# The gathers of an attention's max phase: a two-block buffer with copied indices, or a six-block ring written out in full

## Time and profile before

| what | before |
| --- | --- |
| time, median of 3 | 15416.36 us |
| the profiled execution's span | 15460.3 us |
| max phase: first gather to last product | 11377.7 to 13555.1 us |
| GpSimd there (11400 to 13540): gathers, x1160 | 1107.7 us busy, 975.1 us idle before them |
| VectorE there: largest along rows, x290 | 664.6 us busy, 6.1 us idle before |
| VectorE there: diagonals, x579 | 372.6 us busy |
| VectorE there: fold into `best`, x1160 | 191.7 us busy, 192.5 us idle before |
| VectorE there: keep rows, x289 | 58.4 us busy, 685.9 us idle before, on the gathers |
| TensorE there: products, x2320 | 1357.3 us busy, 783.3 us idle before, on ScalarE's diagonals |
| granted TensorE clock there | 0.8 of full speed |

### The profile page before, as it was taken

The page is one execution under the profiler, slowest core; times in us unless marked ns, Lnnn a source line. Parts: engine busy times, 40 slices in busy tenths (PEclk is TensorE's granted clock), DMA queues, the critical chain, the costliest instruction groups (busy, mean ns, idle before and its releaser), DMA issues. The chain is left out here.

```text
span 15460.3 us, 230158 instructions
## 1 busy us (share of the span) xinstructions
PE 11253.5 (73%) x45932; PEld 7209.3 (47%) x45933; DVE 9064.3 (59%) x28884; ACT 6013.0 (39%) x15907; POOL 4834.8 (31%) x6006
## 2 busy tenths in 40 slices
PE   5666666655767877678767877678656666699989
PEld 3333233323434754357433664347422222289989
DVE  6999999987545455454544445454445555544432
ACT  2665556654200321013200232003246666666633
POOL 0000000001554545455455545555235555500000
PEclk8888888988856997589866999579768888855599
DMA  1000000001333233322433233332200000100000
GB/s 36 1 1 2 1 1 1 1 2 30 116 95 77 70 91 111 87 76 69 107 106 85 70 75 116 99 77 70 52 9 7 7 7 7 7 1 0 0 20 9
DMA packets 473744, 694.65 MB, mean 45 GB/s; under 512 B 120949, under 2 KB 355765, under 8 KB 473527
## 3 DMA queue, kind: packets, MB, share of 16 engines
q0 software_dynamic: 211200, 488.71, 13.2%
q1 hardware_dynamic: 262326, 204.02, 4.2%
HBM read 601.84 MB, written 90.50 MB: 45 GB/s over the span
## 5 line engine op out<-in xcount | busy, mean ns | idle before, releaser
L611 POOL DMA_INDIRECT gnn_rows<-hn_d,gnn_numbers x3616 | 3458.3, 956 | 3309.5 <-issue 3304.9
L620 PE MATMUL psG<-gnn_rows,gnn_onehot 128*128 128x256 f32 x7232 | 2987.7, 524 | 1523.1 <-DMA gnn_rows<-hn_d,gnn_numbers 1425.8
L627 DVE TENSOR_TENSOR Y<-Y,psG 128x256 f32 x3616 | 1524.0, 421 | 2564.1 <-PE psG L620 2014.4
L620 PEld LDWEIGHTS psG<-gnn_rows,gnn_onehot 128*128 128x128 f32 x7232 | 1416.3, 235 | 2957.2 <-DMA gnn_rows<-hn_d,gnn_numbers 2329.7
L1455 PE MATMUL psM<-gat_diag,gat_onehot 128*128 128x512 f32 x2352 | 1378.0, 741 | 815.8 <-ACT gat_diag L1469 815.7
L572 PE MATMUL psL<-gnn_R,gnn_L 128*128 128x452 f16 x6448 | 1306.3, 357 | 337.2 <-ACT gnn_L L559 304.3
L1443 POOL DMA_INDIRECT gat_rows<-tab_d,gat_numbers x1176 | 1123.7, 955 | 986.9 <-issue 986.9
L608 POOL COPY gnn_numbers<-gnn_src 128x4 int32 x904 | 192.3, 213 | 3904.4 <-issue 3592.6
L1455 PEld LDWEIGHTS psM<-gat_diag,gat_onehot 128*128 128x128 f32 x2352 | 532.8, 238 | 1660.3 <-DVE gat_diag L1483 950.8
L1469 ACT ACTIVATE gat_diag<-ident,nil,gat_rows 128x128 f32<-128x128 f32 x2352 | 937.8, 480 | 654.9 <-DMA gat_rows<-tab_d,gat_numbers 654.5
L535 DVE TENSOR_SCALAR gnn_R<-chunk_no,chunk_of 128x452 f16<-128x452 f16 x3224 | 1099.0, 416 | 0.0
(11 more groups left out here) (290 smaller groups left out, 18307.2 us busy)
## 6 DMA issues: line engine op xcount, KB each, us to landing
gnn_rows<-hn_d,gnn_numbers POOLq DMA_INDIRECT x3616, 2.8
k_d<-KV SPq DMA_DIRECT2D x196, 128.0 KB
v_d<-KV SPq DMA_DIRECT2D x196, 128.0 KB
q_d<-QT SPq DMA_DIRECT2D x196, 128.0 KB, 1.8
KIN<-k_d SPq DMA_DIRECT2D x196, 128.0 KB, 2.3
VIN<-v_d SPq DMA_DIRECT2D x196, 128.0 KB, 2.9
QIN<-q_d SPq DMA_DIRECT2D x196, 128.0 KB, 2.3
gat_rows<-tab_d,gat_numbers POOLq DMA_INDIRECT x1176, 2.4
```

Of the source, the lines that this page charges most:

```text
L611: self.nc.gpsimd.indirect_dma_start(out=self.rows[:, i, :], out_offset=None, in_=self.rows_d, in_offset=bass.IndirectOffsetOnAxis(ap=self. ...
L620: last = self.nc.tensor.matmul(psG[:, i, :], self.onehot[:, i, :], self.rows[:, i, :], start=True, stop=True)
L627: self.nc.vector.tensor_tensor(Y[:, t, :], Y[:, t, :], psG[:, UB * b + s, :], ALU.add)
```

```diff
--- before.py
+++ after.py
@@ -54,6 +54,8 @@
 WITH_SIX = sum(len(x) for x in BESIDE)
 WITH_LAYER = 3 * (T - 1) + WITH_SIX * (T - 1) // SIX
 MIXED = LAYERS * WITH_LAYER
+
+GAT_RING = 6
 
 GH, NE = 4, 4
 EF = 512
@@ -1407,10 +1409,9 @@
 
 
         with ExitStack() as own2:
-            numbers = e.sb("gat_numbers", [P, 2, UB], i32, own2)
             oh = e.sb("gat_onehot", [P, 2, UB, P], f32, own2)
             off = e.sb("gat_distance", [P, 2, UB, P], f32, own2)
-            rows = e.sb("gat_rows", [P, 2, UB, TAB], f32, own2)
+            rows = e.sb("gat_rows", [P, GAT_RING, UB, TAB], f32, own2)
             diag = e.sb("gat_diag", [P, 2, UB, GH, P], f32, own2)
             most = e.sb("gat_most", [P, UB, GH], f32, own2)
             psM = e.pb("psM", [P, 2, UB, GH * P], own2)
@@ -1418,14 +1419,16 @@
             nil = e.sb("nil", [P, 1], f32, own2)
             rest_diag_ready = e.sem("gat_rest_diag_ready")
             row_in, node_ready, oh_ready, diag_ready, masked = e.sem("gat_row_in"), e.sem("gat_node_ready"), e.sem("gat_oh_ready"), e.sem("gat_diag_ready"), e.sem("gat_masked")
-            gathered = [e.sem(f"gat_gathered{i}") for i in range(2 * UB)]
+            gathered = [e.sem(f"gat_gathered{i}") for i in range(GAT_RING)]
+            assert BLOCKS % GAT_RING == 0 and GAT_RING % 2 == 0
 
             def blocks(eng, step):
 
-                with eng.Fori(0, BLOCKS // 2 - 1) as j:
-                    step(j * 2 + 1, 1, j, True)
-                    step(j * 2 + 2, 0, j + 1, True)
-                step(BLOCKS - 1, 1, BLOCKS // 2 - 1, False)
+                for r in range(GAT_RING):
+                    step(r, r, 0)
+                with eng.Fori(1, BLOCKS // GAT_RING) as j:
+                    for r in range(GAT_RING):
+                        step(j * GAT_RING + r, r, j)
 
             with nc.Block() as block:
                 @block.sync
@@ -1434,20 +1437,19 @@
 
                 @block.gpsimd
                 def _(pool):
-                    def step(q, b, j, more):
-                        hold(pool, diag_ready, q + 1)
-                        hold(pool, rest_diag_ready, q + 1)
-                        nc.gpsimd.tensor_copy(numbers[:, b, :], e.gat_src[:, bass.ds(q * UB, UB)])
-                        pool.drain()
+                    for q in range(BLOCKS):
+                        r = q % GAT_RING
+                        if q >= GAT_RING:
+                            pool.wait_ge(diag_ready, q - GAT_RING + 3)
+                            pool.wait_ge(rest_diag_ready, q - GAT_RING + 3)
                         for s in range(UB):
-                            nc.gpsimd.indirect_dma_start(out=rows[:, b, s, :], out_offset=None, in_=e.tab_d,
-                                                         in_offset=bass.IndirectOffsetOnAxis(ap=numbers[:, b, s:s + 1], axis=0)).then_inc(gathered[b * UB + s], 16)
-                    step(0, 0, 0, True)
-                    blocks(pool, step)
+                            nc.gpsimd.indirect_dma_start(out=rows[:, r, s, :], out_offset=None, in_=e.tab_d,
+                                                         in_offset=bass.IndirectOffsetOnAxis(ap=e.gat_src[:, q * UB + s:q * UB + s + 1], axis=0)).then_inc(gathered[r], 16)
 
                 @block.tensor
                 def _(pe):
-                    def step(q, b, j, more):
+                    def step(q, r, j):
+                        b = r % 2
                         pe.wait_ge(oh_ready, q + 1)
                         pe.wait_ge(diag_ready, q + 3)
                         pe.wait_ge(rest_diag_ready, q + 3)
@@ -1455,33 +1457,32 @@
                             last = nc.tensor.matmul(psM[:, b, s, :], oh[:, b, s, :], diag[:, b, s, :, :].rearrange("p h n -> p (h n)"), start=True, stop=True)
                         last.then_inc(masked, 1)
                     pe.sem_inc(masked, 2)
-                    step(0, 0, 0, True)
                     blocks(pe, step)
 
                 @block.scalar
                 def _(act):
-                    def step(q, b, j, more):
+                    def step(q, r, j):
+                        b = r % 2
                         hold(act, masked, q + 1)
                         onehots(act, oh[:, b, :, :], off[:, b, :, :], q).then_inc(oh_ready, 1)
+                        hold(act, gathered[r], j * (16 * UB) + 16 * UB)
                         for s in range(BY_DVE, UB):
-                            hold(act, gathered[b * UB + s], j * 16 + 16)
                             for h in range(GH):
-                                last = S.activation(diag[:, b, s, h, :], ident[:, :], ACT.Identity, bias=nil[:, :], scale=rows[:, b, s, HE + GH + h:HE + GH + h + 1])
+                                last = S.activation(diag[:, b, s, h, :], ident[:, :], ACT.Identity, bias=nil[:, :], scale=rows[:, r, s, HE + GH + h:HE + GH + h + 1])
                         last.then_inc(rest_diag_ready, 1)
                     act.sem_inc(rest_diag_ready, 2)
                     hold(act, node_ready, 1)
-                    step(0, 0, 0, True)
                     blocks(act, step)
 
                 @block.vector
                 def _(v):
-                    def spread(q, b, j):
-                        for s in range(UB):
-                            hold(v, gathered[b * UB + s], j * 16 + 16)
-                        V.tensor_copy(rows_all[:, bass.ds(q * UB, UB), :], rows[:, b, :, 0:MSG])
+                    def spread(q, r, j):
+                        b = r % 2
+                        hold(v, gathered[r], j * (16 * UB) + 16 * UB)
+                        V.tensor_copy(rows_all[:, bass.ds(q * UB, UB), :], rows[:, r, :, 0:MSG])
                         for s in range(BY_DVE):
                             last = V.tensor_tensor(diag[:, b, s, :, :], ident[:, :].unsqueeze(1).to_broadcast([P, GH, P]),
-                                                   rows[:, b, s, HE + GH:TAB].unsqueeze(2).to_broadcast([P, GH, P]), ALU.mult)
+                                                   rows[:, r, s, HE + GH:TAB].unsqueeze(2).to_broadcast([P, GH, P]), ALU.mult)
                         last.then_inc(diag_ready, 1)
 
                     def largest(q, b):
@@ -1493,14 +1494,14 @@
                             V.tensor_tensor(best[:, t, :], best[:, t, :], most[:, s, :], ALU.max)
                             v.drain()
 
-                    def step(q, b, j, more):
-                        spread(q, b, j)
-                        largest(q - 1, 1 - b)
+                    def step(q, r, j):
+                        spread(q, r, j)
+                        if not (isinstance(q, int) and q == 0):
+                            largest(q - 1, 1 - r % 2)
                     v.sem_inc(diag_ready, 2)
                     V.memset(nil[:, :], 0.0)
                     V.tensor_copy(node[:, :], e.gat_node[:, :]).then_inc(node_ready, 1)
                     hold(v, row_in, 16)
-                    spread(0, 0, 0)
                     blocks(v, step)
                     largest(BLOCKS - 1, 1)
 
```

## The result

The changed kernel takes 14843.03 us (median of 4 runs, 14837.78 to 14845.97), the kernel before 15416.5 us beside it: a ratio of 0.9629, with 0.9615 to 0.9642 as the 95% interval, or 573 us less. The profiled execution's span is 14844.2 us. Its max phase lasts from 11349.8 us (first gather) to 12946.5 us (start of the last product): 1596.7 us or 5.43 us a block, where it was 2177.4 us or 7.41 us. So the whole difference lies in this phase. The two profiled spans differ by 35 us more than that, 27.9 us ahead of the phase and 7.5 us behind it, in stages that the change doesn't touch; the medians don't show those 35 us.

A forecast was written before the change was run, and what follows sets the result against it. GpSimd bounds the max phase before; afterwards ScalarE and VectorE at 5.35 us a block, with a fifth at TensorE's 6.8 us, give 5.64 us, 1658 us in all, 519 us less: 14,880 us, range 14,760 to 15,040 us.

The forecast's parts named there:

- a drain on GpSimd: Max phase: GpSimd sets the pace at 7.15 us a block, 2.24 us idle before the first gather; removing copy and drain helps.
- a cost of GpSimd itself: Max phase, GpSimd's block: the 2.24 us before the first gather is not a wait for a buffer's release.
- The six-block ring takes the latency off the path: Max phase: six buffers let GpSimd run ahead, so a gather's latency leaves the path; no separate size given.
- GpSimd falls to 5.0 to 5.1 us a block: Max phase: without copy and drain GpSimd needs 4 x (0.95 + 0.30) = 5.0 us a block, perhaps 5.1 with waits.
- The next engine ends the gain at 5.35 us: Max phase: ScalarE at 5.2 and VectorE at 5.1 us a block limit the gain; 5.35 us with waits.
- the clock: Max phase, TensorE: a fifth of blocks at the lower clock take 6.8 us, the others 5.35, giving 5.64 us a block.
- The direction of the clock: Max phase, TensorE: denser work keeps the clock up more often; about a third of blocks low before, a fifth after.
- The strongest way to end slower: Max phase: 1176 written-out gathers come late, 1.3 us before each, 9.0 us a block, about 15,885 us; slower at all: 0.03.

## Why the prediction was right

**The main cause: a drain on GpSimd.** The prediction read from the timeline that GpSimd paced the max phase, at 7.15 us a block, and that 2.24 us of it stood idle between the index copy and the first gather, behind a drain. With the drain put back into the changed kernel and nothing else, the kernel took 15405.28 us against 14843.03 us: 562 of the 573 us come back. With an index copy put back without a drain it took 14844.55 us. So what the change gained is the drain, and the fixed index columns matter because with them no copy, and so no drain, stands before the gathers. The 2.24 us were a common gap, but some are over 3 us and the average is 2.5 us; so a block took 7.41 us and not 7.15.

**It was read as a cost of GpSimd itself and not as a wait for a buffer.** It was no wait for a buffer, and that could be told beforehand from the index copy, which began as soon as the last gather's issue ended although the release of a buffer stood in front of it. With the gathers written out but two blocks of rows as before, the kernel took 14909.7 us: 506 us of the gain without the deeper ring. But it was no fixed cost of GpSimd either. The drain lasts until the gathers before it have landed: the next gather starts 0.63 to 0.67 us behind VectorE's start on their rows in over nine of ten blocks, and that start comes anywhere from 2.4 to 4.1 us behind the last gather's.

**The six-block ring takes the latency off the path, it said.** That was credited to the wrong part of the change. Most of the latency was on the path through the drain and left with it. The ring was worth 67 us together with the longer loop turn, of which the loop turn makes some 29 by an estimate from VectorE's idle time. Behind the drain, where GpSimd itself was the slowest, the difference is 10 us (15405.28 against 15415.65 us), which isn't clear of noise. The Trainium skill's DMA: Bandwidth & Descriptors, under "Anatomy of one DMA — SWDGE (gpsimd) path", gives some 2 us of fixed time to a DMA issued from GpSimd, most of it until the data is confirmed; the trace agrees with the size, at 2.4 us from issue to landing before and after, and doesn't show how it divides. That time is the same, only hidden now.

**GpSimd falls to 5.0 to 5.1 us a block, it said.** A gather now takes 0.980 us with 0.30 us before it, 4 x 1.28 = 5.1 us, and GpSimd waits for VectorE at the end of the ring.

**The next engine ends the gain at 5.35 us, it said, ScalarE at 5.2 and VectorE at 5.1 us.** The order was the other way: VectorE's blocks are 5.41 us apart on average, ScalarE needs 1453.9 / 281 = 5.17 us. The sum for VectorE left out 0.37 us a block (105.3 us over 282 blocks) that pass before it begins the next one. With its folds left out the kernel took 62 us less, and then ScalarE was busy 97% of the time and GpSimd had no more than 21 us in 1480 to spare. As a bound, 5.35 us was near enough.

**The term that was mis-sized: the clock.** The prediction took a fifth of the blocks at the lower of TensorE's two levels, 6.8 us each in place of 5.35, which adds 0.29 us a block: 5.64 us, and 1658 us for the phase. Measured were 5.43 us and 1596.7 us. For one thing the share was smaller. The granted clock rose from 0.83 to 0.86 in the stretches before to 0.95 to 0.97 after. With levels of 0.5 and 1 (0.50 from 13760 to 13960 us before, 1.00 from 12214 to 12223 us after), 0.96 is a share of (1 - 0.96) / 0.5 = 8% of the time at the lower level, and 0.85 before was 30%. With 8% of the blocks the same sum gives 0.08 x 6.8 + 0.92 x 5.35 = 5.47 us. For another, a slow product hardly reached the path: VectorE, which set the pace, waited for products for 9.2 us in 281 blocks, 0.03 us a block. The forecast of 14,880 us came as near as it did in part by luck, since the clock's term was too large and VectorE's 5.35 us too small.

The direction of the clock was argued rightly: TensorE's idle time ahead of a block's products fell from 783.3 / 290 = 2.7 us to 427.5 / 281 = 1.5 us on average, and with the drain back, and the pauses with it, the clock was 0.86 again. The Trainium skill's TensorE: Matmul & The Clock Gate, under "Loop structure matters more than you think", says that the loop nest settles whether the matmuls stay at the higher clock; the trace agrees, with the same products at 0.86 or 0.96 as their spacing changed. The trace before, whose blocks come some 7.4 us apart throughout the phase, doesn't give the size of the effect.

**The strongest way to end slower, code that comes late because it runs once, didn't come about.** 977 of the 1141 gathers from 11380 to 12900 us stood behind an issue gap of 0.3 us on average (300.4 us in all), as in the loop; the others waited for VectorE or ScalarE.

## What to carry to other kernels

When an engine stands idle at one fixed place of every turn and the profile names no other engine for it, look in the source for a drain there and in the sequencer's records for its length. Here it cost 2.5 us on average in each of 294 turns, a wait for the last gathers to land, and giving the gathers an address that needs no copy removed it. The graph layer's own gathers still stand behind a copy and a drain in the changed kernel, 904 times; what that is worth there was not measured.

Deepen a ring only when the engine that fills it has time left: behind the slowest engine it was worth 10 us, not clear of noise, and after the repair 67 us together with the longer loop turn. Then price the next two engines before planning more: after this change three engines need 5.1 to 5.4 us a block, and 1.3 us taken off one of them gave only 62 us over 294 blocks.

## What the runs showed of the hardware that was not expected

A drain on GpSimd behind indirect DMAs is far longer than the copy it guards (0.2 us): 4.8 us in the sequencer by the median, over 2 us of it after the last gather's issue has ended. It is not the copy that it waits for, since with the drain put back alone, without a copy, the gap was 2.6 us on average. By its timing it is the landing of the gathers: in the kernel before and in the one with the drain alone, the next gather follows VectorE's start on the landed rows by 0.63 to 0.67 us in over nine of ten blocks, while that start itself comes from 2.4 to 4.1 us behind the last gather's. The runs don't show what signal ends the drain.

A copy of indices between gathers took 0.195 us on average in the kernel before and 0.403 us in the changed kernel with a copy, but no drain, put back (three columns in place of four, a source at a fixed address). VectorE was busier then; the runs don't show more of the cause, and it cost nothing.

TensorE's clock rose as a by-product: a quarter less time a block brought the granted clock from 0.86 to 0.96, and TensorE's busy time for the 2352 records of products of the phase fell from 1378.0 to 1144.5 us.
